# Top-32 masks by Sign on every second head, wider value mixes on GpSimd, and the attention path chosen once

**Profiler page.** How to read it: one execution, slowest core, us unless ns; L and a number is a source line. 1 busy time by engine, 2 the same in 40 slices (tenths; PEclk the granted TensorE clock), 3 DMA queues, 4 the chain that set the end, 5 groups by cost and what they waited for, 6 DMA issues and landing times.

```text
span 3117.8 us, 36715 instructions
## 1 busy us (share of the span) xinstructions
PE 2327.0 (75%) x12668; PEld 1309.0 (42%) x12668; DVE 1488.6 (48%) x4356; ACT 1414.6 (45%) x2202; POOL 934.0 (30%) x591
## 2 busy tenths in 40 slices
PE   0565797989974996668895658895659895668894
PEld 0532222222222664346553346553346563346563
DVE  8655002121221121794652794652795652795552
ACT  3043576766750222551462561362561372561372
POOL 1023000100002112460291460291460292360192
PEclk9987898989986998669997669997669997669997
DMA  1054744334152111103031103031103031003031
GB/s 58 5 191 147 132 58 71 48 69 57 37 179 54 45 46 37 34 6 106 22 42 30 34 6 107 22 42 30 35 1 112 21 42 30 28 1 105 0 41 29
DMA packets 176807, 168.36 MB, mean 54 GB/s; under 512 B 84064, under 2 KB 147168, under 8 KB 176576
## 3 DMA queue, kind: packets, MB, share of 16 engines
q1 hardware_dynamic: 169088, 156.36, 21.6%
q0 software_dynamic: 7504, 9.35, 1.6%
HBM read 133.52 MB, written 32.32 MB: 53 GB/s over the span
## 4 chain that ended last, share of the span: by engine, by line
PE 41%; DVE 19%; POOL 15%; issue 13%; ACT 6%; DMA 4%; SPq 1%; another core or an unknown queue 1%; DVEq 0%; POOLq 0%; ACTq 0%; PEldq 0%
POOL sb_arena L720 7%; POOL sb_xtn L718 6%; PE ps L1275 5%; PE ps L1286 4%; DVE sb_xnT L2289 4%; PE ps L1539 3%; ACT sb_arena L941 3%; PE ps L1443 2%; PE ps L1609 2%; PE ps L1456 2%; PE ps L1462 2%; PE ps L1589 2%; PE ps L1598 2%; PE ps L1580 2%; PE ps L1486 2%
## 5 line engine op out<-in xcount | busy, mean ns | idle before, releaser
L941 ACT ACTIVATE sb_arena<-ps 128x1024 f32<-128x1024 f32 x416 | 402.9, 1021 | 179.2 <-PE ps L1275 174.0
L2289 DVE MAX8 sb_xnT<-sb_arena 128x8 f32<-128x60 f32 (+1 forms) x1728 | 246.9, 205 | 80.4 <-ACT sb_arena L1035 80.4
L1275 PE MATMUL ps<-sb_arena 96*128 96x512 bf16 x832 | 242.8, 399 | 56.3 <-issue 38.7
L830 POOL TENSOR_TENSOR sb_arena<-sb_arena 128x1601 f32<-128x1601 f32 x56 | 174.0, 3108 | 236.7 <-DVE sb_arena L2277 236.7
L2440 DVE TENSOR_REDUCE sb_arena<-ps 128x2 f32<-128x1024 f32 x128 | 156.2, 1223 | 178.2 <-PE ps L1679 178.1
L1119 ACT ACTIVATE sb_arena<-ps,sb_arena 128x512 f32<-128x512 f32 x256 | 176.2, 688 | 128.1 <-DVE sb_arena L2440 119.9
L1286 PE MATMUL ps<-sb_arena 128*32 128x512 f32 x1664 | 228.9, 623 | 1.4 <-ACT sb_arena L941 1.4
L720 POOL TENSOR_TENSOR sb_arena<-sb_arena,sb_xtn 128x512 f32<-128x512 f32 x168 | 218.4, 1300 | 13.2
L767 POOL DMA_INDIRECT taken_rows<-sb_taken,sb_slots x32 | 31.3, 979 | 606.8 <-DVEq L2057 598.2
L1647 PE MATMUL ps<-sb_ident,sb_arena 128*128 128x128 f32 x1024 | 147.5, 285 | 81.9 <-ACT sb_arena L1119 81.7
L718 POOL TENSOR_TENSOR sb_xtn<-sb_arena 128x512 f32<-128x512 f32 x168 | 186.1, 1108 | 13.2
(11 more groups left out here) (342 smaller groups left out, 4509.1 us busy)
## 6 DMA issues: line engine op xcount, KB each, us to landing
sb_arena<-in_ctxT SPq DMA_DIRECT2D x13, 1601.0 KB, 7.4
sb_arena<-k_spill SPq DMA_DIRECT2D x96, 208.0 KB, 8.6
sb_arena<-in_dft SPq DMA_DIRECT2D x5, 2048.0 KB, 7.7
k_spill<-sb_arena SPq DMA_DIRECT2D x12, 832.0 KB, 5.2
sb_arena<-in_w SPq DMA_DIRECT2D x16, 512.0 KB, 6.3
sb_arena<-in_idft SPq DMA_DIRECT2D x4, 2048.0 KB, 8.7
sb_arena<-in_wf SPq DMA_DIRECT2D x8, 1024.0 KB, 12.1
o_rows<-sb_arena SPq DMA_DIRECT2D x32, 256.0 KB, 2.4
```

The costliest lines, as they stand in the source:

```text
L830: G.tensor_tensor(e, e, kept01[:, n % 2, 0:GKEYS], ALU.mult).then_inc(p1_kept, 1)
L941: A(probs0[:, 2 * (m % 4):2 * (m % 4) + 2, :], ps[:, 2 * (m % 2):2 * (m % 2) + 2, :], ACT.Exp).then_inc(pair_probs, 1)
L1275: ins = mm(ps[:, 2 * (m % 2) + i, :], k_stack[0:NSPLIT, h, k * P:(k + 1) * P], q_stack[0:NSPLIT, h, :], start=True, stop=True)
L2289: ins = V.max(cand[:, n % 2, 8 * j:8 * j + 8], s_sb[:, n % 6, c0:c0 + w])
```

**Old kernel.**

| | us |
|---|---|
| time, median of 3 runs | 3111.38 (3104.88 to 3117.22) |
| profiled execution, its time | 3119.56 |
| its span | 3117.8 |
| PE busy | 2327.0 |
| DVE busy | 1488.6 |
| ACT busy | 1414.6 |
| POOL busy | 934.0 |

**Reference program.**

```python
x = x + _L0_xattn_ref(_layernorm(x), ctx_768, ...)      # 16 heads, softmax over 1601 keys
x = x + _L0_ffn_ref(_layernorm(x), ...)                 # top-2 of 8 experts
x = x + _L1_xattn_ref(_layernorm(x), ctx_768, ...)      # top-32 attention, below
x = x + _L1_ffn_ref(_layernorm(x), ...)                 # 16 heads, values mixed from 8 experts, below

# _L1_xattn_ref: H, DH, K_TOP = 4, 32, 32
scores = jnp.einsum('bthd,bghd->bhtg', Q, K) / np.sqrt(DH)
topv, topi = jax.lax.top_k(scores, K_TOP)
probs = jax.nn.softmax(topv, axis=-1)
attn = jnp.zeros_like(scores).at[bi, hi, ti, topi].set(probs)
attn_mean = attn.mean(axis=1)
c_t = jnp.einsum('btg,bgd->btd', attn_mean, V)

# _L1_ffn_ref: H, DH, E, K = 16, 64, 8, 2
w, sel = jax.lax.top_k(gate_v, K)
mix_v = jnp.einsum('bthk,bthke->bthe', jax.nn.sigmoid(w), jax.nn.one_hot(sel, E))
proj_v = jnp.einsum('btc,edc->bted', x, Wv)
v = jnp.einsum('bthe,bted->bhtd', mix_v, proj_v)
probs = softmax(einsum(q * scale, k)); attn = einsum(probs, v)
mask_o = jax.nn.one_hot(top_k(gate_o, K)[1], E).sum(axis=3)
res = jnp.einsum('bthe,bthd,efd->bthf', mask_o, attn, Wo)
```

**Change tried.**

- Top-32: heads with even n get their mask on ScalarE, as Sign(score + bias), +1 or -1, with the bias worked out by three small VectorE operations so that a score equal to the threshold comes out positive. Its row sum is the sum of signs, hence the second constant. Heads with odd n keep VectorE's comparison. What scales the masked exponentials becomes Relu in place of Copy, and VectorE's last two heads take max(mask, 0).
- ScalarE copies the count out after it has scaled the head before; VectorE reads the count of an even head two steps of the search later (k 6 in place of 4). TensorE runs the scores four steps ahead in place of three, and the transposes after the count.
- GpSimd mixes values in pieces of 4, 4, 2 and 2 heads in place of six of 2. `spread(1)` to `spread(3)` move behind the last head of the batch.
- The branch on the path encloses the loop over batches, in place of standing in it, on TensorE, VectorE and ScalarE.

```diff
@@ -36,7 +36,8 @@
 ICH = INNER // P
 
 H1, D1, TOPK = 4, 32, 32
-ALL_DECIDED = int(np.float32(P * TOPK).view(np.int32))
+ALL_DECIDED = [int(np.float32(P * n).view(np.int32)) for n in (GKEYS - 2 * TOPK, TOPK)]
+HALF_ULP = 2.0 ** -24
 DROPPED = -3.4e38
 STEPS = [((0, 400), (400, 400)), ((800, 401), (1201, 400))]
 PART = 60
...
@@ -305,6 +307,7 @@
         p2 = at(o, [4, SEQ]); o += 4 * SEQ
         pT2 = at(o, [4, SEQ]); o += 4 * SEQ
         S2_BANKS = (0, 1, 6, 7)
+        MIXES = ((4, 4), (8, 4), (12, 2), (14, 2))
         assert o <= ARENA - 1024 - 7680, o
         o = AFTER_CTX
         o_sb = at(o, [2, TILES, 2 * D2]); o += 2 * TILES * 2 * D2
...
@@ -826,6 +830,8 @@
                 for n in range(TILES * H1 - 2):
                     e = probs1[:, n % 3, 0:GKEYS]
                     pool.wait_ge(e1_ready, nth(b, e1_ready, n + 1))
+                    if n % 2 == 0:
+                        pool.wait_ge(sign_ready, nth(b, sign_ready, n // 2 + 1))
                     pool.wait_ge(w1_ready, nth(b, w1_ready, n + 1))
                     G.tensor_tensor(e, e, kept01[:, n % 2, 0:GKEYS], ALU.mult).then_inc(p1_kept, 1)
                     if n >= 1:
@@ -838,8 +844,8 @@
                 pool.wait_ge(mix_ready, nth(b, mix_ready, 1))
                 pool.wait_ge(pv_ready, nth(b, pv_ready, TILES))
                 pool.wait_ge(v2_first, nth(b, v2_first, 1))
-                for pair in range(2, H2 // 2):
-                    mix_values(G, 2 * pair, 2, v_tmp2, link)
+                for h0, nh in MIXES:
+                    mix_values(G, h0, nh, v_tmp2, link)
                     pool.drain().then_inc(v2_rest, 1)
                 close_batch(pool, 2 + b)
 
...
@@ -973,15 +979,16 @@
                     A(xnT[:, c, :], ps[:, 4 + c, :], ACT.Copy).then_inc(xT_ready, 1)
 
             close_input(act)
-            for b in range(NBATCH):
-                mark = n_ln[0]
-                with act.If(use_general != 0):
+            mark = n_ln[0]
+            with act.If(use_general != 0):
+                for b in range(NBATCH):
                     if b:
                         deviation()
                         gate_exp(b - 1)
                     attend_general(b)
-                with act.Else():
-                    n_ln[0] = mark
+            with act.Else():
+                n_ln[0] = mark
+                for b in range(NBATCH):
                     attend_bounded(b)
             deviation()
             gate_exp(NBATCH - 1)
...
@@ -1052,7 +1059,7 @@
                     if n % H1 == 0 and t >= 2:
                         act.wait_ge(aT_done, nth(b, aT_done, 4 * (t - 1)))
                     p = probs1[:, n % 3, 0:GKEYS]
-                    A(p if n % H1 else p_mean[:, t % 2, 0:GKEYS], p, ACT.Copy, scale=stat1[:, n % 3, WEIGHT:WEIGHT + 1]).then_inc(p1_scaled, 1)
+                    A(p if n % H1 else p_mean[:, t % 2, 0:GKEYS], p, ACT.Relu, scale=stat1[:, n % 3, WEIGHT:WEIGHT + 1]).then_inc(p1_scaled, 1)
 
                 for k in range(KCH):
                     if k in (0, 2, 4):
@@ -1063,20 +1070,25 @@
                 for n in range(TILES * H1):
                     if n + 3 < TILES * H1:
                         score_out(n + 3)
+                    if n % H1 == 3 and n > H1:
+                        attn_turned(act, A, b, n // H1 - 1)
                     act.wait_ge(top_ready, nth(b, top_ready, n + 1))
                     if n >= 3:
                         probs_used(n - 3)
                     bias = stat1[:, n % 3, NEG:NEG + 1]
                     A(probs1[:, n % 3, 0:GKEYS], s_sb[:, n % 6, 0:GKEYS], ACT.Exp, bias=bias).then_inc(e1_ready, 1)
-                    act.wait_ge(count_done, nth(b, count_done, n + 1))
-                    A(kept[0:1, n:n + 1], ps[0:1, 7, 3 * P:3 * P + 1], ACT.Copy).then_inc(count_ready, 1)
+                    if n % 2 == 0:
+                        if n >= 2:
+                            act.wait_ge(count_done, nth(b, count_done, n - 1))
+                            act.wait_ge(p1_kept, nth(b, p1_kept, n - 1))
+                        A(kept01[:, 0, 0:GKEYS], s_sb[:, n % 6, 0:GKEYS], ACT.Sign, bias=under[:, 2:3], accum_out=kept_by_row[:, 0, :]).then_inc(sign_ready, 1)
                     A(top_e[:, n % 2, :], top[:, n % 2, :], ACT.Exp, bias=bias,
                       accum_out=stat1[:, n % 3, SUM:SUM + 1]).then_inc(sum1_ready, 1)
                     if 1 <= n < TILES * H1 - 1:
                         scale_head(n - 1)
-                    if n % H1 == 2 and n > H1:
-                        attn_turned(act, A, b, n // H1 - 1)
-                    if n % H1 == 0 and n > H1:
+                    act.wait_ge(count_done, nth(b, count_done, n + 1))
+                    A(kept[0:1, n:n + 1], ps[0:1, 7, 3 * P:3 * P + 1], ACT.Copy, scale=1.0 if n % 2 else -1.0).then_inc(count_ready, 1)
+                    if n % H1 == 1 and n > 2 * H1:
                         context_out(n // H1 - 2)
                 context_out(TILES - 2)
                 attn_turned(act, A, b, TILES - 1)
...
@@ -1515,7 +1529,10 @@
 
                 def count(n):
 
-                    pe.wait_ge(choice_ready, nth(b, choice_ready, n + 1))
+                    if n % 2 == 0:
+                        pe.wait_ge(sign_ready, nth(b, sign_ready, n // 2 + 1))
+                    else:
+                        pe.wait_ge(choice_ready, nth(b, choice_ready, n // 2 + 1))
                     if n >= 1:
                         pe.wait_ge(count_ready, nth(b, count_ready, n))
                     ins = mm(ps[0:1, 7, 3 * P:3 * P + 1], kept_by_row[:, n % 2, :], ones[:, :], start=True, stop=True)
@@ -1542,23 +1559,22 @@
 
                 pe.wait_ge(mask_ready, nth(b, mask_ready, 1))
                 for n in range(len(COLS), len(COLS) + KCH):
-                    if n - len(COLS) in (0, 2, 4):
+                    if n - len(COLS) in (0, 2, 4, 6):
                         scores((n - len(COLS)) // 2)
                     context_item(n)
                 pe.wait_ge(c_ready, nth(b, c_ready, len(COLS) + KCH))
                 for n in range(TILES * H1):
-                    if n + 3 < TILES * H1:
-                        scores(n + 3)
-                    if n % H1 == 2 and n > H1:
-                        turn_probs(n // H1 - 1, range(KCH - 1))
-                    if n % H1 == 0 and n > H1:
-                        context(n // H1 - 2, 1)
+                    if n + 4 < TILES * H1:
+                        scores(n + 4)
                     if n % H1 == 3 and n > H1:
                         pe.wait_ge(aT_ready, nth(b, aT_ready, 4 * (n // H1)))
                     count(n)
                     if n % H1 == 3 and n > H1:
                         context(n // H1 - 1, 0)
+                    if n % H1 == 0 and n > H1:
+                        context(n // H1 - 2, 1)
                     if n % H1 == 2 and n > H1:
+                        turn_probs(n // H1 - 1, range(KCH - 1))
                         pe.wait_ge(count_ready, nth(b, count_ready, n + 1))
                         turn_probs(n // H1 - 1, [KCH - 1])
                 context(TILES - 2, 1)
...
@@ -1652,7 +1668,7 @@
                     if s == 0:
                         pe.wait_ge(v2_first, nth(b, v2_first, 1))
                     if t == 0 and pair >= 2:
-                        pe.wait_ge(v2_rest, nth(b, v2_rest, pair - 1))
+                        pe.wait_ge(v2_rest, nth(b, v2_rest, sum(h0 <= 2 * pair for h0, nh in MIXES)))
                         pe.wait_ge(o_scaled, nth(b, o_scaled, pair - 1))
                     pe.wait_ge(p2T_ready, nth(b, p2T_ready, 2 * s + 2))
                     for k in range(TILES):
@@ -1690,8 +1706,7 @@
                 pe.wait_ge(o_spread, nth(b, o_spread, 16 * H2))
                 for n in range(4):
                     if n % 2 == 0:
-                        for m in (n // 2, n // 2 + 2):
-                            pe.wait_ge(blk_ready, nth(b, blk_ready, m + 1))
+                        pe.wait_ge(blk_ready, nth(b, blk_ready, 2 + n))
                     for i in range(GROUP):
                         for half in range(2):
                             g = half * NGROUP // 2 + n * GROUP + i
...
@@ -2305,18 +2321,27 @@
                         else:
                             ins = V.match_replace(c, eights[:, 8 * r:8 * r + 8], c, DROPPED)
                         ins.then_inc(cand_step, 1)
-                        if k == 4 and n >= 1:
+                        if k == (4 if (n - 1) % 2 else 6) and n >= 1:
                             settle(n - 1)
                             weight(n - 1)
                         search(n + 1, k)
                         dve.wait_ge(cand_step, nth(b, cand_step, steps_of * n + k + 1))
                     if n >= 3:
                         dve.wait_ge(p1_scaled, nth(b, p1_scaled, n - 2))
-                    V.tensor_scalar(st[:, NEG:NEG + 1], eights[:, 0:1], -1.0, None, ALU.mult).then_inc(top_ready, 1)
-                    if n >= 2:
```

(61 more changed lines are left out.)

**Effect.** The edit saved 4.3% of the run time.

The changed kernel takes 2976.43 us (median of 4 runs, 2974.51 to 2979.95) against 3112.04 us before: ratio 0.9567, 95% interval 0.9545 to 0.9589, 135.6 us less.

What follows compares the result with a forecast made beforehand. The prediction took GpSimd's last mixes to set the time at the fourth layer's end. Gains of 40 us there, 12 in the top-32 steps and 8 at the branch gave 3111 - 60 = 3051 us, range 3015 to 3085.

Steps and rivals of the forecast that it cites:

- the three places: Two in each of four batches (end of fourth layer, top-32 steps), one at first-layer batch boundaries: 40, 12 and 8 us gained.
- the fourth layer: End of the fourth layer: moved spreads and wider mixes gain 10 us a batch, 40 in all.
- the 21 us behind the last mix: TensorE and ScalarE finishing steps VectorE held up; at 3.1 us a step about 12 us would remain.
- a later start of the third pair of heads: Fourth layer: mixing four heads first makes pair 2 wait longer, which may cost 2 us.
- The branch outside the loop: First layer: a single branch removes a jump at three batch boundaries, 3.50 us of issue in the chain; about 8 us gained.
- The top-32 steps: VectorE loses 8 comparisons a batch, 15 us, and gets 4.4 us of small operations; 12 us gained in all.
- The reason given: Top-32 steps: VectorE then waits at the later count for Exp, Sign and scaling in a row, so only part is gained.
- The 3 us a batch: Top-32 steps: the gain counted per batch, out of a possible 10 us.
- The way to the slower side: Late count makes VectorE wait some 2 us in each of 64 steps, about 128 us; time about 3149 us; slower 0.03.

**Why the prediction was wrong.**

The forecast was 3051 us (3015 to 3085); it came out at 2976 us. The direction was right, and so were the three places, but two of three terms were far too small and the third about twice too large. The figures of stretches are from traces, the times of kernels are medians.

**Main cause, the fourth layer: forecast 40 us, measured about 89.** In each batch VectorE had stood 27 us in a spread (the writing of a block of output gates), waiting for GpSimd's last value mix only because the block lies over buffers of the mixes, and with it had stood the row maxima that ScalarE and TensorE needed. The forecast saw that. The step that failed is what it left of the 21 us behind the last mix: 12 us, for the four value steps of the last pair of heads at 3.1 us each, so that 9 were gained. From the last mix to the end of the last value product it was 25.4 us and is 11.3 us, so the four steps take about what the forecast gave them; but it took them off a stretch of 21 us that ends before the last two steps' products. Cut at the same instruction 7.4 us are left of 21.5, and 14 are gained. Part of that is the clock: after 17.8 us without work TensorE's granted clock was 0.53 for the first 7 us, and 16 value products took 1.98 us; now it is 1.00 there and they take 1.09 us. With the spreads alone put back the kernel took 3041.3 us, 65 more (58 of them in this layer), and the last maximum of the last batch came 18.8 us after the last mix in place of 3.2.

The forecast also netted the wider mixes against a later start of the third pair of heads, to about 1 us a batch. They gave 7.4 to 8.3 us: 60 instructions in place of 90 (30 of the 60 are wider, not all of them), some 0.3 us for each one less (8.3 / 30), more than half of it in their own durations (107.86 to 102.18 us busy) and not in the gaps between them. The later start cost nothing that shows: in one batch TensorE stands 4.0 us for the mixes, where it stood 6.0. With six mixes of two heads alone the kernel took 3017.6 us, 41 more (32.5 in this layer by the trace). The moved spreads and the wider mixes together, 58.0 and 32.5 us, make the layer's gain.

**The branch outside the loop: forecast 8 us, measured 34 to 43.** The forecast took one gap of 3.5 us at each of the three boundaries between batches of the first layer, read at the last one. It is the cheapest: the other two have a second, longer gap two or four matmuls later, and the chain of before already showed one:

```profile
620.85 3.45 issue
...
627.32 6.50 issue
```

The five gaps of TensorE make 26.6 us (3.29 and 8.75, 3.45 and 7.63, 3.50), and the matmuls behind them run slowly: four take 1.89 us where they take 1.03 without the jump. With only the branch put back in the loop the kernel took 3019.6 us, 43 more, and its first layer ended 39.7 us later than the changed kernel's, 34 to 36 later than that of four others with the branch outside. With the branch in the loop but the unused general path left out it took 2971.8 us. So the cost is that of jumping far, not of branching.

**The top-32 steps: forecast 12 us, measured 6.6.** From a batch's first Exp to its first mix the four batches took 956.8 us and take 950.2; with these steps alone put back it was 956.8 again. By the median times that kernel lost 12 us, but 3.7 of the 9.9 us by which its trace is longer lie in the first layer, where nothing was changed, so the 12 us agree with the forecast by luck. The reason given held: VectorE's gain of comparisons goes into waiting for a count that comes behind Exp, Sign and the scaling on ScalarE. In the second batch it waited 13.2 us at the count with Sign and 3.2 us without. The three small operations took 0.57 us together, forecast 0.55. The 3 us a batch were a guess at what would be left; 1.6 were.

**The way to the slower side**, VectorE waiting 2 us more in each of 64 steps, was there in part: it waited 13.2 us at the count in a batch of 16 steps, where the kernel before waited 2.3, so 0.7 us more a step; that is about what Sign had taken off it (15.0 - 4.6 = 10.4 us a batch).

**What to carry to other kernels.**

When an engine waits for a slow helper only to reuse a buffer, price the wait by what it holds up behind it and not by its own length: here one spread of 1.2 us that stood 27 us (15 us with the wider mixes) cost 14 to 16 us a batch. A runtime branch with a large body that isn't taken held this loop up by 8 to 17 us a pass; put it around the loop, and sum all the gaps behind the jump, at every pass, and not the first of one. When a stretch is priced by what must follow an event, cut before and after at the same instruction. And compare stretches that no edit touched: here they scatter by 5 us, as much as the smallest term. When work moves from one engine to another and both are nearly as busy, look for the result that the first one then has to wait for.

**What the runs showed of the hardware.**

- A jump over the general path held the first layer up by 10 to 12 us at the entry and by 8 to 17 us at a boundary (the largest with some of the entry in it). TensorE stood without a wait 3.3 to 3.7 us and, at two of three boundaries, again 7.6 to 8.8 us after two or four matmuls. Three jumps over a few instructions cost 0 to 5.4 us together, no more than the scatter.
- After 17.8 us without work TensorE was granted 0.53 of its clock for 7 us, and its value products took 1.98 us for 16 in place of 1.09.
- GpSimd's elementwise instructions took 1.12 and 1.27 us at 512 elements a partition and 2.05 and 2.43 us at 1024 (multiply and add, on average), so joining two saves 0.1 to 0.2 us, and the gap of 0.07 us with it.
- ScalarE went from Exp to Sign and Relu and back with one table load at the start of a batch's steps, as with Exp and Copy before; a Sign of 1601 elements a partition took 1.62 us, like an Exp (1.63 us).
